# Layer-0 attention in tiles of 8 heads by 16 queries, with the relative products on 32x32 corners of TensorE

## The edit

- Layer 0's attention runs over 8 pairs of blocks of 16 queries. A tile's 128 rows are 8 heads x 16 queries; a pair gives 4 tiles (2 blocks, 2 groups of heads), and pair s needs only the first 32(s+1) keys. The pairs of the upper 128 queries come first.
- The relative term needs no skewing: `er_s` holds Er transposed, shifted by one column for each of 16 query positions; the queries are projected with repeated weights (`rep`), masked so that each query row meets its own shift, and multiplied on 32x32 corners of TensorE (`mine`, four row and column groups). The product with the keys adds to the same bank, in f32 over 64 rows, with each head's queries zeroed outside the head.
- The round trip of the relative term through memory and layer 0's bf16 stacks go away, as do the steps "g" and the load of the identity, which GpSimd now makes. The expert weights are loaded right behind the first inputs; Wq, Wk of layer 0 and the columns of constants come by ScalarE's queue.
- The first two of the 8 steps of MoE0's first product are split: their upper 128 tokens (`m0_upper`) are multiplied during and behind the last pairs, the lower 128 when their rows are ready.

```diff
+    pairs = [("pair", b, i) for i in range(PAIRS + 3)]
+    return ([("load", b, None), ("ctx", b, None), ("stat", b, "X"), ("wide", b, None), ("norm", b, ("X", None)), ("turn", b, None),
+             ("k0", b, None), ("q0", b, None), ("rep", b, 0), ("rep", b, 1)]
+            + pairs[0:1] + [("v", b, 0), ("v_aug", b, 0)] + pairs[1:2] + [("k", b, 2), ("split", b, "k")] + pairs[2:4]
+            + [("v", b, 2), ("v_aug", b, 2)] + pairs[4:7]
+            + [("x1", 1, "attention"), ("stat", 1, "X1")] + pairs[7:8] + [("norm", 1, ("X1", None))] + pairs[8:9] + [("turn", 1, None)]
+            + pairs[9:10] + [("m0_upper", b, 0)] + pairs[10:]
+            + [("m0_upper", b, 1), ("x1", 0, "attention"), ("stat", 0, "X1"), ("norm", 0, ("X1", None)), ("turn", 0, None),
+               ("route", b, 0), ("base", b, "X1")]
             + mix[0:3] + ...
...
+        def pair_width(s):
+            return 2 * BLK * (s + 1)
...
+            def repeated_queries(hg):                                   # TensorE, step "rep"
+                bank_ = REP_BANKS[hg]
+                ...
+                for k in range(HG):
+                    for g in range(QUAD):
+                        ins = pe.matmul(bank_[32 * g:32 * (g + 1), n * k:n * (k + 1)],
+                                        wq_rep[:, HG * hg + k, :, :].rearrange("p r d -> p (r d)"), tokens[:, :, g, :],
+                                        start=True, stop=True)
...
+            def pair(i, vs):                                            # TensorE
+                ...
+                    for pos in range(2):
+                        a = 2 * s + pos
+                        at = SEQ - BLK * (a + 1)
+                        for hg in range(2):
+                            if pos == 0:
+                                free(banks[hg])
+                            for g in range(QUAD):
+                                mine = slice(32 * g, 32 * (g + 1))
+                                pe.matmul(banks[hg][mine, SEQ * pos:SEQ * pos + w],
+                                          rep_q[mine, a, HG * hg:HG * (hg + 1), :].rearrange("p h r -> p (h r)"),
+                                          er_s[mine, at:at + w], start=pos == 0, stop=False)
+                    for pos in range(2):
+                        for hg in range(2):
+                            mine = slice(HG * DH * hg, HG * DH * (hg + 1))
+                            ins = pe.matmul(banks[hg][:, SEQ * pos:SEQ * pos + w],
+                                            own_q[mine, 2 * s + pos, :, :, :].rearrange("p g h r -> p (g h r)"), k_nat[mine, 0:w],
+                                            start=False, stop=pos == 1)
+                ...
+                if 1 <= i <= PAIRS:
+                    pe.wait_ge(pair_exped, 4 * i)
+                    ...                                                 # transposes of pair i - 1: 8 of an upper pair, 4 of a lower
+                if i % 2 and 3 <= i <= 9:
+                    ...                                                 # values, 64 query columns a product, 4 heads side by side
+                    for group in range(HEADS // 4):
+                        for tc in range(tile + 1):
+                            for c in range(4):
+                                head = 4 * group + c
+                                ins = pe.matmul(O[32 * c:32 * c + VCOL, P * group + lo:P * group + lo + 4 * BLK],
+                                                v_aug[:, 0, tc, head, :], weights[:, :, head // HG, :, head % HG, :],
+                                                start=tc == 0, stop=tc == tile)
...
+            def pair(i):                                                # VectorE; ScalarE then takes the exponential
+                    for hg in range(2):
+                        v.wait_ge(pair_scored, 2 * i + hg + 1)
+                        for pos in range(2):
+                            k, at = pair_slot(i, hg, pos), BEFORE - BLK * (2 * s + pos)
+                            t.done(v.tensor_tensor_reduce(sc0[:, k, 0:w], PAIR_BANKS[i % 2][hg][:, SEQ * pos:SEQ * pos + w],
+                                                          upto[:, at:at + w], -SCALE, BIG, ALU.add, ALU.min, nmax0[:, k:k + 1]),
+                                   pair_max)
...
-                if kind == "g" and arg % 2:
-                    w = arg // 2
-                    save_g(w)
-                    if w == 2:
-                        stack_k(0, 0, 0)
-                        stack_k(0, 0, 1)
-                        stack_q(0, b, 0)
-                    if w >= 2:
-                        load_rel(w - 2)
-                    ...
```

More of the change, by code:

```diff
@@ L47 @@
 VCOL = DH + 1
-RELW = P + SEQ
+BLK = 16
+BLOCKS = SEQ // BLK
+HG = HEADS // 2
+PAIRS = BLOCKS // 2
+QUAD = 4
+SHIFTS = BLK // QUAD
+HALF = PAIRS // 2
+PAIR_ORDER = (*range(HALF, PAIRS), *range(HALF))
+RELW = SEQ + BLK
+BEFORE = SEQ - BLK
 ALL = 2
@@ L55 @@
 COL_HEAD = COL_FB1 + CHF
-NCOL = COL_HEAD + HEADS
+COL_ROW = COL_HEAD + HEADS
+COL_BQR = COL_ROW + SHIFTS
+COL_OWN = COL_BQR + SHIFTS * HEADS
+COL_CAUSAL = COL_OWN + HG
+NCOL = COL_CAUSAL + BLK
 ROW_BV, ROW_BO, ROW_G, ROW_B, ROW_R, ROW_FB2 = 0, 3, 5, 8, 11, 12
@@ L73 @@
 LAG1 = (3, CLUMPS1)
+UPPER_FIRST = 2
 def unit_count(a):
-    return HEADS if a == 0 else HEADS // 2
+    return HEADS // 2
 def whole(a, b, u):
-    return a > 0 and b == 0 and u < WHOLE
+    return b == 0 and u < WHOLE
 def unit_steps(a):
@@ L216, in __call__ @@
     def __call__(self, kind, b):
-        return max(self.of[kind, b], self.of[kind, ALL])
+        return max(self.of[kind, k] for k in ((*range(TILES), ALL) if b == ALL else (b, ALL)))
 TURNS = [
@@ L339, in build @@
         const, o_clear, eps_set = sem("const"), sem("o_clear"), sem("eps_set")
+        ctx_turned, ctx_read = sem("ctx_turned"), sem("ctx_read")
+        ident_set, upto_set, p0_clear = sem("ident_set"), sem("upto_set"), sem("p0_clear")
+        wq_spread, q_nat_ready = sem("wq_spread"), sem("q_nat_ready")
+        q_nat_mm, k_nat_mm = sem("q_nat_mm"), sem("k_nat_mm")
+        rep_mm, rep_ready, k_nat_ready = sem("rep_mm"), sem("rep_ready"), sem("k_nat_ready")
+        own_act, own_ready = sem("own_act"), sem("own_ready")
+        pair_scored, pair_max, pair_exped, pair_turned = (sem(f"pair_{n}") for n in ("scored", "max", "exped", "turned"))
+        pair_act, pair_dve, pair_pv, pair_o = (sem(f"pair_{n}") for n in ("act", "dve", "pv", "o"))
+        pair_o_turned, pair_done = sem("pair_o_turned"), sem("pair_done")
         vec, act_ = sem("vec"), sem("act_")
@@ L354, in build @@
         q_stacked = [sem(f"q_stacked_{run}") for run in range(Q_RUNS)]
-        k_stacked = [[sem(f"k_stacked_{a}_{half}") for half in range(2)] for a in range(3)]
+        k_stacked = [[sem(f"k_stacked_{a}_{half}") for half in range(2)] for a in range(1, 3)]
         qk, scored, exped, ptT = sem("qk"), sem("scored"), sem("exped"), sem("ptT")
@@ L515, in _ @@
                         q_splits += 1
-                        by_tile = [(q_runs + k, i) for k, i in enumerate([b] if q_of == 0 else tiles(b))]
+                        by_tile = [(q_runs + k, i) for k, i in enumerate(tiles(b))]
                         q_runs += len(by_tile)
@@ L748, in _ @@
                 if kind == "q":
-                    before = {0: [], 1: [(q_saved[0], 16)], 2: [(q_saved[1 + b % TILES], 16)]}[arg]
+                    before = [(q_saved[b], 16)] if arg == 2 else []
                     high(n, b, arg, q_proj, Y, COL_BQ, q_parts, before, q_high)
-                if kind == "k" and arg:
+                if kind == "k":
                     act.wait_ge(k_proj, n + 1)
@@ L825, in values, with natural_queries @@
                 read_by(V_BANKS[a], (v_ready, n + 1))
-            def relative(h):
-                pe.wait_ge(q_whole, 1)
-                if h % GROUP == 0:
-                    pe.wait_ge(er_dve if h < 2 * GROUP else er_pool, h // GROUP % 2 + 1)
-                bank_ = G_BANKS[h % 4]
-                free(bank_)
-                for half, (lo, hi) in enumerate(((P, SEQ), (0, SEQ))):
-                    c0, c1 = score_cols(0, half)
-                    ins = pe.matmul(bank_[:, c0:c1], q_full[:, P * half:P * (half + 1)], er_s[:, h, lo:hi],
-                                    start=True, stop=True)
-                ins.then_inc(g_mm, 1)
-                read_by(bank_, (g_dve if h % 2 else g_act, h // 2 + 1))
+            def natural_queries(turns):
+                pe.wait_ge(wq_in, 16)
+                pe.wait_ge(turn_read, turns)
+                free(Y)
+                pe.matmul(Y[:, 0:SEQ], wa_s[:, W_Q[0], :], xT[:, :], start=True, stop=True).then_inc(q_nat_mm, 1)
+                read_by(Y, (q_nat_ready, 1))
@@ new lines, in turn_ctx, with natural_keys @@
+            def turn_ctx():
+                pe.wait_ge(c_in, 16)
+                free(CTX_BANK)
+                for i in range(TILES):
+                    ins = pe.transpose(CTX_BANK[:, P * i:P * (i + 1)], C[:, i, :], idt[:, :])
```

(80 more changed lines are left out.)

367 lines of the change are left out of this document (230 added, 137 removed).

## What the kernel has to compute

```python
# per core: x, ctx are 256 x 128 f32; 16 heads of 8; Er is 256 x 8
def layer0_attention(query, key, value, ...):          # query = layernorm(x), key = value = ctx
    q, k, v = heads(query @ Wq.T + bq), heads(key @ Wk.T + bk), heads(value @ Wv.T + bv)
    QEr = einsum('bhsd,ld->bhsl', q, Er)
    Srel = skew(QEr)                                   # Srel[s, t] = QEr[s, 255 - s + t] for t <= s
    attn = (einsum('bhsd,bhtd->bhst', q, k) + Srel) / sqrt(8)
    attn = softmax(where(causal, attn, -inf))
    return einsum('bhst,bhtd->bhsd', attn, v)

x = x + layer0_attention(layernorm(x), ctx, ctx, ...)
x = x + moe0(layernorm(x))        # "MoE0": 16 experts 128 -> 256 (gelu) -> 128, top 2, all computed, then weighted
x = x + decoder(layernorm(x), ctx)  # layer 1: self-attention, cross-attention with ctx, a feed-forward, 3 layernorms
x = x + moe1(layernorm(x))        # 16 experts 128 -> 64 -> 128, top 4, and one shared expert
```

## The kernel as it stood

| what | before |
|---|---|
| time, median of 3 runs | 196.39 us (196.32 to 198.65) |
| the profiled execution's own time | 197.15 us |
| its span, slowest core (core 2); all cores | 195.4 us; 189.4 to 195.4 us |
| busy of TensorE / VectorE / ScalarE / GpSimd | 141.6 / 122.0 / 100.0 / 43.8 us |
| moved by DMA | 20.10 MB in 12663 packets |

### Its profile

How to read it: one execution, slowest core, us unless ns; L and a number is a source line. 1 busy time by engine, 2 the same in 40 slices (tenths; PEclk the granted TensorE clock), 3 DMA queues, 4 the chain that set the end, 5 groups by cost and what they waited for, 6 DMA issues and landing times.

```text
span 195.4 us, 3574 instructions; the slowest of 8 cores (189.4 to 195.4 us)
## 1 busy us (share of the span) xinstructions
PE 141.6 (72%) x1132; PEld 113.8 (58%) x1132; DVE 122.0 (62%) x456; ACT 100.0 (51%) x261; POOL 43.8 (22%) x63
## 2 busy tenths in 40 slices
PE   0049880397774999999935889979878975778764
PEld 0028770275442888999923677767645663766653
DVE  2931940286757625526339797977776976799563
ACT  3014330288763386451022679965796963339640
POOL 2999400331401000000099000000000000103351
PEclk9999996559998599999999799999999999699999
DMA  6400579997899994400000540000030000000000
GB/s 86 122 0 26 192 181 215 357 312 248 250 328 317 336 372 180 126 2 0 2 3 16 131 139 0 7 3 20 23 84 0 0 5 2 0 0 3 13 0 15
DMA packets 12663, 20.10 MB, mean 103 GB/s; under 512 B 2876, under 2 KB 10332, under 8 KB 12444
## 3 DMA queue, kind: packets, MB, share of 16 engines
q1 hardware_dynamic: 12644, 19.88, 33.9%
HBM read 15.41 MB, written 4.46 MB: 102 GB/s over the span
## 4 chain that ended last, share of the span: by engine, by line
PE 39%; DVE 23%; DMA 15%; ACT 9%; issue 8%; SPq 3%; POOL 1%; DVEq 0%; ACTq 0%; POOLq 0%
PE bank L969 8%; PE bank L981 7%; DMA g_dram<-rel 5%; PE bank L878 5%; ACT p_s L676 4%; DMA rel<-g_dram 4%; DVE ns L1126 3%; SPq L429 3%; PE bank L864 3%; DVE sc_s L1188 3%; PE bank L902 3%; PE bank L837 2%; DMA q_half<-q_dram 2%; DVE w_s L401 2%; PE bank L800 2%
## 5 line engine op out<-in xcount | busy, mean ns | idle before, releaser
L676 ACT ACTIVATE p_s<-sc_s,nmax 128x256 f32<-128x256 f32 (+1 forms) x96 | 40.1, 482 | 21.4 <-DVE nmax L1188 21.0
L878 PE MATMUL bank<-idt,p_s 128*128 128x128 f32 x176 | 30.9, 298 | 2.4 <-ACT p_s L676 2.2
L1188 DVE CUSTOM_DVE_ANT_0 sc_s<-bank,mbias 128x256 f32<-128x256 f32 x64 | 24.0, 419 | 6.0 <-PE bank L864 5.9
L878 PEld LDWEIGHTS bank<-idt,p_s 128*128 128x128 f32 x176 | 21.5, 151 | 9.3 <-ACT p_s L676 7.6
L800 PE MATMUL bank<-idt,ns 128*128 128x128 f32 x12 | 3.9, 369 | 21.1 <-DVE ns L1126 19.5
L1188 DVE CUSTOM_DVE_ANT_0 sc_s<-bank,rel 128x128 f32<-128x128 f32 (+1 forms) x32 | 9.8, 355 | 12.3 <-POOL rel L582 11.8
L401 POOL TENSOR_SCALAR w_s<-k_full,col 128x256 f32<-128x256 f32 x10 | 9.3, 952 | 34.7 <-PE bank L981 34.7
L969 PE MATMUL bank<-xT,w_s 128*128 128x256 f32 x64 | 16.8, 420 | 0.0
L1196 DVE COPY pT<-bank 128x512 f32<-128x512 f32 (+1 forms) x24 | 15.4, 643 | 2.2 <-PE bank L878 2.0
L800 PEld LDWEIGHTS bank<-idt,ns 128*128 128x128 f32 x12 | 1.7, 169 | 22.5 <-issue 11.7
L668 ACT ACTIVATE pT<-bank 128x512 f32<-128x512 f32 (+1 forms) x24 | 13.4, 557 | 2.6 <-PE bank L878 2.5
(11 more groups left out here) (155 smaller groups left out, 294.8 us busy)
## 6 DMA issues: line engine op xcount, KB each, us to landing
w_s<-w_in SPq DMA_DIRECT2D x8, 512.0 KB, 10.6
g_dram<-rel SPq DMA_DIRECT2D x8, 384.0 KB, 6.0
rel<-g_dram SPq DMA_DIRECT2D x8, 384.0 KB, 7.2
k_stack<-k_dram SPq DMA_DIRECT2D x18, 96.0 KB
wm_s<-wm_in SPq DMA_DIRECT2D x1, 1728.0 KB, 17.1
row<-rows_in SPq DMA_DIRECT2D x1, 640.0 KB, 10.4
k_dram<-k_parts SPq DMA_DIRECT2D x9, 64.0 KB
q_stack<-q_dram SPq DMA_DIRECT2D x1, 576.0 KB
```

What stands on the lines that cost most here:

```text
L676: t.done(act.activation(p_s[:, m % 3, lo:hi], sc_s[:, m % 3, lo:hi], ACT.Exp, bias=nmax[:, m % HEADS, j:j + 1], scale=-1.0), exped)
L878: ins = pe.transpose(bank_[:, to:to + P], p_s[:, e % 3, lo:lo + P], idt[:, :])
L1188: t.done(v.tensor_tensor_reduce(sc_s[:, m % 3, lo:hi], score_bank(m)[:, lo:hi], add, -SCALE, BIG, ALU.add, ALU.min, nmax[:, m % HEADS, j:j ...
```

## Timing with the edit

The kernel now needs 4.2% less time.

| what | before | after |
|---|---|---|
| time, median | 196.35 us (195.58 to 198.65) | 188.02 us (187.29 to 190.18) |
| ratio to before | | 0.9576, 95% interval 0.9521 to 0.9630 |
| the profiled execution's own time | 197.15 us | 188.31 us |
| its span, slowest core; all cores | 195.4; 189.4 to 195.4 us | 186.5; 179.4 to 186.5 us |
| busy of TensorE / VectorE / ScalarE / GpSimd | 141.6 / 122.0 / 100.0 / 43.8 us | 146.1 / 116.0 / 96.2 / 36.6 us |

A forecast was written before the change was run, and what follows sets the result against it. It took the kernel before to be bound first by a chain of transfers, then by an engine. Lower rows at +0.2 us, 2.4 us off for early expert products and 1.8 for the clock summed to -4.0: 192.4 us, range 185 to 201.

The forecast's parts named there:

- a chain of transfers: Layer 0's attention before: projected queries at 14.7 us, skewed relative products back at 49.2, lower rows turned at 62.88.
- TensorE's own work: New tiles of layer 0's attention: TensorE is on the path, with 39 us of work behind the repeated queries.
- +0.2 us: End of layer 0's attention: lower rows ready at 63.5 us, about where they were.
- The sum: Lower rows' time: tiles start near 19 us, 39 of TensorE, 2.5 of stalls, 3 of chain, giving 63.5 us.
- The product with the keys: In the tiles: 32 products, 144 columns on average at 2.36 ns a column, 11 us.
- The values: In the tiles: value products of 192 records, 6.3 us.
- The relative products: In the tiles: 128 products, or 256 records, at 33 ns a record, 8.4 us.
- The tail: End of the tiles: chain from the last value product to the turned lower rows, 3 us.
- The start of the tiles: Before the tiles: repeating the queries takes 128 records, 4.2 us, behind 14.7, so tiles start near 19 us.
- 4.2 us from MoE0: MoE0's start: 2.4 us off for the upper half of eight expert products, 1.8 for the slow clock.
- The clock term: MoE0's first product: slow clock at its start goes away, 24 records at 308 ns against 235, 1.8 us off.
- The case for slower: Tiles: 576 small records at 50 ns, lower tiles stall, 10 us more, 202 us; slower by over 2% 0.23.

## Looking back

### Why the prediction was right in direction and half as large as it should have been

The main cause of the 8.3 us is the round trip of the relative term through memory. With that trip alone taken out of the kernel before (the products used unskewed; the expert weights behind it in the queue load earlier, but MoE0's stage stays at 34.6 us) the kernel took 190.9 us, 5.5 us less than before. The change does that and also replaces the bf16 stacks of layer 0 and the 16 units of one head by 32 tiles, and splits MoE0's first product; together this is worth the other 2.8 us or so. The kernel after with only the split taken back had ratios to before of 0.9592 and 0.9578, against 0.9576 and 0.9571 with it, so the split's part is not resolved (within about 2 us), and by these ratios most of the 2.8 us lies with the tiles and the stacks. How these two divide was not tested.

Point by point:

- The prediction said that a chain of transfers bounds the kernel before, and that TensorE idles for it. Right: without the trip the kernel before was 5.5 us faster.
- It said that TensorE's own work would be on the path of the new tiles. Right for the most part: from the first product of the tiles to the turned lower rows TensorE was idle for only 3.4 to 4.9 of 34 to 37 us. But this work can't be counted one to one. With the 128 relative products left out (9.8 to 11.3 us of TensorE's work on each core) the stretch shrank by 4.5 us, from 36.0 to 31.5 on the median core, and the kernel took 187.4 us, 0.6 us less than after. TensorE waited more (5.3 to 7.3 us), and on three cores the clock fell to 0.73 to 0.80 between 35 and 50 us, where every core of after had 1.00; these three took 33.4 to 34.9 us for the stretch, the other five 29.9 to 31.7. The Trainium skill's page "TensorE: Matmul & The Clock Gate", section "What's actually happening", says that "the default state is throttled, and activity releases the throttle"; the trace agrees, eight transposes of one form taking 1.10 us before a wait of 1.82 us for ScalarE and 1.97 us some microseconds behind it.
- It put the lower rows, turned before at 62.9 us on the slowest core, at 63.5 us: no gain. This is the step that failed, by the size of its terms. They were turned at 56.65 us on the slowest core of after, 6.2 us earlier, and on the median core at 52.4 instead of 58.5. (Its +0.2 us is counted from the end of the copy that turns them, 63.27 us; from the start at 62.88 it is +0.6.) The sum was 19 us of start, 39 of TensorE, 2.5 of stalls and 3 of tail. The last three, 44.5 us together, measured 36.0: TensorE was busy for 32.6 us of it and idle for 3.4. By groups of instructions, the work that the sum lists came to 34.7 us instead of 39; neighbouring groups overlap, which took off more.
  - The product with the keys was put at 11 us, by a rate of full 128-row products. On the slowest core it took 7.2 us (1.1 us for the eight records of 256 columns, 137 ns each). The likely reason is that the two groups of heads use the two halves of the rows, and alternate; no run tested it.
  - The values were put at 6.3 us, at 33 ns a record of 128 columns; they took 3.4 us, 18 ns a record, with 64 columns.
  - The relative products were put at 8.4 us and took 11.2. The first two pairs ran at the low clock in part (2.36 and 2.15 us for 160 and 192 columns, where a core whose clock was 1.00 took 1.29 and 1.50, and 9.8 us for all of them), and 144 columns on average are more than the 128 of the rate used.
  - The tail from the last value product to the turned rows took 4.5 us instead of 3, but 2.8 us of work that the sum had already counted lie in it: the two early expert steps (2.2 us) and transposes of the output (0.6). So stalls and tail together added 3.4 us of idle time, not 5.5.
- The start of the tiles was put at 19 us. The slowest core had 20.7, the median core 16.6. That 19 lies near the first is luck. The number rested on a core whose first normalization had taken 6.4 us, ten times what seven of the eight cores took, and it held no term for VectorE's masks on the repeated queries, for which TensorE waited 3.5 us.
- It expected 4.2 us from MoE0: 2.4 from the split and 1.8 from a clock that would no longer be low at its start. The stage became 2.6 us shorter (34.7 to 32.1), and all of it is the split's: with only the split taken back the stage took 34.6 us. The clock term came to nothing. Without the split the first 24 records of the expert product took 7.0 to 8.4 us at a granted clock of 0.64 to 0.78, as before (7.0 to 8.3 us at 0.65 to 0.77), since TensorE still idles for the layernorm of the lower rows. With the split they took 5.42 us at a clock of 0.69 and at a clock of 1.00 alike, since at 1.00 TensorE waits 1.42 us for ScalarE's first gelus. And the split's 2.6 us in the stage did not show in the total: 188.9 us with it and 189.35 without, on one chip.
- The case for slower was that small products cost 50 ns a record. They cost 18 (values), 25 (repeated queries, 3.2 us over 128) and 44 ns (relative, 11.2 us over 256). It would have come true in another form: with the four products of one 32x32 corner issued one behind the other the kernel took 211.3 us, over 20 us more. The Trainium skill's page "TensorEngine Tiling (Array Packing)", section "Key Properties", says: "Different tiles can execute LdWeights and Matmul in parallel". The trace agrees, with 58 ns a record of 256 columns over four corners in turn and 144 ns in the other order. The low clock between 20 and 35 us (0.50 to 0.53, though TensorE was busy all that time) is part of the 20 us.

The two errors in opposite steps, the attention 6 us too late and MoE0 1.6 us too fast, left the sum at -4.0 us where -8.3 were measured.

### What to carry to other kernels

Before costing the engines of a new scheme, try what the old one does without its trip through memory: here that one removal was two thirds of the gain. Small products on corners of TensorE cost by busy time over count and by the order in which corners follow each other, not by their mean duration; cost each at its own width and at its own share of rows and columns. Work taken off TensorE can come back as waits and as a lower clock, and a gain that is seen on the median core can still miss the slowest one, so look for both in the traces before counting it. Compare the clock only between cores that began the stage at the same time: with the same work, cores that began the tiles late had 0.77 to 0.89 between 20 and 35 us and the others 0.87 to 1.00.

### What the hardware showed that was not expected

VectorE's short operations at the start cost ten times more when GpSimd is in the midst of long ones. In the kernel before, slowest core, from 5.13 us (timeline: start us, us, engine, line, operation, out<-in, count):

```profile
5.13 6.44 DVE L1126 TENSOR_SCALAR ns<-xs,mv,rstd 128x128 f32<-128x128 f32 x2 [0.77 <-ACT rstd L639]
...
5.11 3.75 POOL L408 TENSOR_TENSOR w_s<-er_all,col 128x1024 f32<-128x1024 f32 x2 [3.14 <-DMA col<-cols_in]
```

and on core 0, where VectorE began first, at 4.45 us:

```profile
4.45 0.60 DVE L1126 TENSOR_SCALAR ns<-xs,mv,rstd 128x128 f32<-128x128 f32 x2 [0.77 <-ACT rstd L639]
...
5.47 5.77 POOL L408 TENSOR_TENSOR w_s<-er_all,col 128x1024 f32<-128x1024 f32 x2 [3.50 <-DMA col<-cols_in]
```

On the slowest core GpSimd had begun 20 ns before VectorE; on core 0 VectorE was done before GpSimd began. The kernel after has the same trap in milder form: the slowest core, with GpSimd's fills from 9.17 us on, against core 5:

```profile
9.23 2.27 DVE L1296 TENSOR_SCALAR ns<-xs,mv,rstd 128x128 f32<-128x128 f32 x2
14.62 3.79 DVE L1369 TENSOR_SCALAR own_q<-q_nat,col 128x256 f32<-128x256 f32 x4 [3.12 <-ACT q_nat L676]
...
9.17 10.39 POOL L590 TENSOR_SCALAR_AFFINE_SELECT pick<-pick 16x2048 bf16<-16x2048 bf16 x6
```

```profile
7.59 0.69 DVE L1296 TENSOR_SCALAR ns<-xs,mv,rstd 128x128 f32<-128x128 f32 x2 [0.35 <-ACT rstd L651]
11.39 2.88 DVE L1369 TENSOR_SCALAR own_q<-q_nat,col 128x256 f32<-128x256 f32 x4 [3.12 <-ACT q_nat L676]
...
8.27 10.46 POOL L590 TENSOR_SCALAR_AFFINE_SELECT pick<-pick 16x2048 bf16<-16x2048 bf16 x6
```

On core 5 the normalization was done, at 8.28 us, when the fills began.

Cores in which the two normalizations took 2.1 to 2.3 us started their tiles 2 to 4.7 us later than the others: one core of eight in this trace, two in the second trace of the same kernel, five in one trace of the kernel without the split and none in the other, seven in the one without relative products, which is the 3.1 us by which that one's tiles began later. The Trainium skill's page "SBUF — State Buffer", section "Who interferes with whom", says that VectorE in a 2-port performance mode and GpSimd contend for a shared pair of ports, and that the one that issues second fully blocks. The traces agree in kind, with 6.44 us against 0.60: VectorE's first operation ended at 7.09 us, just behind GpSimd's first at 7.01. The second was held for longer than one operation of GpSimd, to 11.57 us, over the rest of GpSimd's work on these tiles (to 8.86) and two fills (to 11.49). That moving the fills would make the slowest core faster was not tried.
